# First experts scatter two batches' results by token and choice; attention B reads them plainly; the order of waits at the seams is rearranged

**Trace summary.** The page is one execution under the profiler, slowest core; times in us unless marked ns, Lnnn a source line. Parts: engine busy times, 40 slices in busy tenths (PEclk is TensorE's granted clock), DMA queues, the critical chain, the costliest instruction groups (busy, mean ns, idle before and its releaser), DMA issues. The chain is left out here.

```text
span 1269.3 us, 24595 instructions
## 1 busy us (share of the span) xinstructions
PE 1088.9 (86%) x6892; PEld 809.3 (64%) x6892; DVE 851.1 (67%) x2732; ACT 671.6 (53%) x1875; POOL 618.5 (49%) x750
## 2 busy tenths in 40 slices
PE   4588999999845999967999999999999826899978
PEld 2244455555324999954677777777777625799965
DVE  4565788887344766635867878778676535777758
ACT  2155777666622444423777777786877712344421
POOL 3133456666753000034565677786564744566630
PEclk8688999999966999976999999999999967999989
DMA  3466864553337565521010133131200133655444
GB/s 113 84 193 205 249 191 119 153 164 101 98 139 235 162 177 168 168 80 48 18 34 22 53 99 105 51 116 41 95 26 18 43 120 109 190 158 153 143 174 173
DMA packets 118580, 151.99 MB, mean 120 GB/s; under 512 B 13506, under 2 KB 103358, under 8 KB 117296
## 3 DMA queue, kind: packets, MB, share of 16 engines
q1 hardware_dynamic: 77360, 86.67, 23.0%
q0 software_dynamic: 14944, 37.64, 9.0%
q10 hardware_dynamic: 26144, 26.12, 6.5%
HBM read 78.35 MB, written 76.07 MB: 122 GB/s over the span
## 5 line engine op out<-in xcount | busy, mean ns | idle before, releaser
L1815 PE MATMUL f_experts_ps_g<-f_experts_rows_t,f_experts_stage 128*128 128x128 f32 x1536 | 207.8, 279 | 1.0 <-DVE f_experts_act_t L1885 0.6
L1815 PEld LDWEIGHTS f_experts_ps_g<-f_experts_rows_t,f_experts_stage 128*128 128x128 f32 x1536 | 191.0, 196 | 2.2 <-issue 0.8
L1373 POOL TENSOR_SCALAR g_w<-g_w,b_share 128x256 f32<-128x256 f32 x128 | 132.2, 1033 | 113.2 <-DVE b_share L1649 110.4
L1108 DVE TENSOR_REDUCE a_row_max<-a_ps_m 128x2 bf16<-128x512 f32 (+1 forms) x192 | 129.6, 683 | 52.0 <-PE a_ps_m L880 51.0
L1513 ACT ACTIVATE g_w<-b_ps_s,b_peak 128x256 f32<-128x256 f32 x256 | 119.0, 470 | 82.9 <-DVE b_peak L1656 82.2
L1009 ACT ACTIVATE a_probs<-a_ps_s 128x512 f32<-128x512 f32 x192 | 113.7, 603 | 80.8 <-PE a_ps_s L848 80.3
L1366 POOL DMA_INDIRECT b_got<-results,g_slot_out x64 | 69.3, 1083 | 172.2 <-POOLq L139 157.7
L815 POOL TENSOR_SCALAR_AFFINE_SELECT a_probs<-a_probs 128x512 f32<-128x512 f32 x128 | 85.8, 678 | 105.9 <-ACT a_probs L1009 105.3
L1860 POOL DMA_INDIRECT chosen<-f_experts_res,f_experts_target x96 | 97.7, 1017 | 71.7 <-issue 47.7
L1412 PE MATMUL b_ps_s<-b_k_t,b_weights_q_t 128*128 128x256 f32 x512 | 132.6, 381 | 0.0
L1841 ACT COPY f_experts_rows_t<-f_experts_ps_t 128x256 f32<-128x256 f32 x192 | 71.4, 372 | 113.9 <-PE f_experts_ps_t L1806 113.6
(11 more groups left out here) (317 smaller groups left out, 2449.4 us busy)
## 6 DMA issues: line engine op xcount, KB each, us to landing
slots_in<-a_zeros ACTq DMA_DIRECT2D x16, 1040.0 KB, 5.8
f_experts_rows<-slots_in SPq DMA_DIRECT2D x96, 130.0 KB, 2.2
f_experts_rows<-slots_in SPq DMA_DIRECT2D x96, 128.0 KB, 2.2
results<-f_experts_res SPq DMA_DIRECT2D x96, 128.0 KB, 2.0
g_w<-a_scratch SPq DMA_DIRECT2D x48, 192.0 KB
g_w<-in_w ACTq DMA_DIRECT2D x4, 2048.0 KB, 9.4
chosen<-b_zeros SPq DMA_DIRECT2D x8, 1024.0 KB, 6.1
store_got<-chosen SPq DMA_DIRECT2D x8, 1024.0 KB, 10.9
```

Of the source, the lines that this page charges most:

```text
L1108: nc.vector.tensor_reduce(row_max[:, c, first:first + reps], ps_m[:, n % 2].rearrange("p (r s) -> p r s", s=(c + 1) * P), AX.X, ALU.max).t ...
L1373: nc.gpsimd.tensor_scalar(probs[:, n % PROBS, 0], probs[:, n % PROBS, 0], share[:, n % SMALL, 0:1], None, ALU.mult).then_inc(p_scaled, 1)
L1815: last = nc.tensor.matmul(ps_g[:, j % 2, half * P:(half + 1) * P], stage[:, j % STAGES, k, half * INNER:(half + 1) * INNER], rows_t[:, j % ...
```

**Old kernel.**

- time, median of 3 runs (lowest, highest): 1270.76 us (1267.73, 1274.75)
- the profiled execution: its time, its span: 1271.08, 1269.3 us
- busy: TensorE, VectorE, ScalarE, GpSimd: 1088.9, 851.1, 671.6, 618.5 us
- TensorE busy in A, first experts, fill of B (553.3 to 598): 307.56 of 390, 152.38 of 163.3, 30.04 of 44.7 us
- TensorE busy in the heads of B (598 to 1012), tail of B (1012 to 1055), second experts (1055 to 1218): 392.03 of 414, 12.01 of 43, 155.37 of 163 us
- gathers of attention B: count, mean of one on GpSimd: 64, 1.08 us

**Computes.**

```python
x = x + attn_a(layernorm(x))     # x: 8 batches x 256 tokens x 256; 32 query heads, 8 key heads of 8, causal
x = x + ffn(layernorm(x))
x = x + attn_b(layernorm(x))     # 16 heads, low-rank q and kv
x = x + ffn(layernorm(x))

def ffn(h):                      # 32 experts, each token chooses 4
    xr = rmsnorm(h, norm_w)
    w, ids = top_k(softmax(xr @ gate_w.T), 4); w = w / w.sum()
    # row of (token, choice) -> its expert's buffer; silu(row @ w13_gate) * (row @ w13_up) @ w2
    routed[token] = sum over the 4 choices of w * expert_row
    return h + routed + (silu(xr @ shared_gate) * (xr @ shared_up)) @ shared_down
```

**Patch.** The routers of both attentions write marks into the rows that they send: A for the first experts at column 256, B for the second experts four columns further. The first experts, besides storing each block, scatter it into a new array `early`, bounded to the first two batches (rows of others fall outside the bound). Attention B loads `early` with four plain DMAs and gathers only the other six batches. Further: in A, the memset of `k_t` is moved behind the first root, the wait for the zeros behind the first slots, T1 of the first batch from slot 12 to slot 8, and the first load of maxima ahead of the next batch's store; slots come before the shared expert's addition; the last but one batch's sends in B stand after the last batch's roots but for two; owners are loaded before the first transpose; and activation tables are loaded ahead by a one-column instruction.

```diff
-DW = D + TOPK
+DW = D + 2 * TOPK
+EARLY = 2
 # Router (A: marks at column D; DeferringRouter, B: marks at D + TOPK)
+    def marked_at(self):
+        return D                      # B: D + TOPK
     def scale(self, dve, b, c):
+        self.nc.vector.tensor_scalar(xin[:, at:at + 1], self.g.const("marks"), float((b * 2 + c) * P * TOPK), None, ALU.add)
...
-            in_=self.xin[:, s, c, 0:D + self.marks(k)], ...
+            in_=self.xin[:, s, c, 0:self.marked_at() + TOPK - k], ...
 # attention A
+        return {**{v: name for v, name in SLOTS_OF.items() if name != "T1"}, 8: "T1"} if t == -1 else SLOTS_OF
...
+                if t == 0:
+                    load_maxima(t, 0)        # before read(T0, t + 1) and the store of parts_t
...
-            nc.gpsimd.memset(k_t[64:KROWS + 1]..., -1.0).then_inc(keys_made, 1)
-            pool.wait_ge(keys_made, 1)
...
                         root(t + 3)
+                        if t == FIRST:
+                            pool.wait_ge(root_ready, 1)
+                            nc.gpsimd.memset(k_t[64:KROWS + 1]..., -1.0).then_inc(keys_made, 1)
+                            pool.wait_ge(keys_made, 1)
...
-            act.wait_ge(zeros_made, 1)
+            act.wait_ge(globals_made, 1)
+            nc.scalar.activation(warm[:], g.minus_half[:], ACT.Exp)
...
                         if v == 19:
+                            router.slots(dve, t - 3)
+                        if v == 21:
                             router.add_shared(dve, t - 3, ...)
-                        if v == 21:
-                            router.slots(dve, t - 3)
 # attention B
+    def combined_at(t, v):
+        i = (t + 2) * 2
+        if t == -2 and v >= 12:
+            return [(v - 10, k) for k in range(TOPK)] if v < 14 else []
+        if not 0 <= t + 2 < B or t == -1:
+            return []
+        return [(i, v)] if v < TOPK else [(i + 1, v - 6)] if 6 <= v < 6 + TOPK else []
+    def sends_at(t, v):
+        if t == B:
+            return {5: (0,), 9: (1,), 12: range(2, 2 * TOPK)}.get(v, ())
+        return (v - 5,) if 5 <= v < 5 + 2 * TOPK else ()
+            for i in range(EARLY * 2):       # SyncE, first of all
+                sp.dma_start(early[:, i], g.early[i * P * TOPK:(i + 1) * P * TOPK].rearrange("(p k) d -> p k d", k=TOPK)).then_inc(early_loaded[i], 16)
...
-                    if v >= 13 and 0 <= t + 3 < B:
+                    if v >= 13 and EARLY <= t + 3 < B:
                         gather((t + 3) * 2, v - 13)   # the other gathers likewise
...
+            nc.scalar.activation(warm[:], g.minus_half[:], ACT.Exp)
             prepare.scalar(act)
...
-                dve.wait_ge(gathered[k], 16 * (i + 1))
+                if i < EARLY * 2:
+                    dve.wait_ge(early_loaded[i], 16)
+                    rows = early[:, i, k]
+                else:
+                    dve.wait_ge(gathered[k], 16 * (i - EARLY * 2 + 1))
+                    rows = got[:, k]
 # both experts
-        width = DW if over else D
+        marked_at = D + TOPK if over else D
+        width = marked_at + TOPK
+        into, bound = (g.chosen, NTOK * TOPK - 1) if over else (g.early, EARLY * T * TOPK - 1)
...
-                    turn(t)
                     if t % RING == 0:
                         owners[t // RING] = table_lap(pe, g.owner, registers, t // RING, E - 1)
+                    turn(t)
...
+            nc.scalar.activation(warm[:], g.minus_half[:], ACT.Silu)
...
-            if over:
-                for j in range(BLOCKS):
-                    scatter(j)
+            for j in range(BLOCKS):
+                scatter(j)
+            for s in range(RING):
+                pool.wait_ge(scattered[s], 16 * LAPS)
+            if wait_next:
+                wait_next(pool)
...
-                if over:
-                    if t >= 2:
-                        aim_at(t - 2)
-                    if 0 <= t - 1 < BLOCKS:
-                        aim(t - 1)
+                if t >= 2:
+                    aim_at(t - 2)
+                if 0 <= t - 1 < BLOCKS:
+                    aim(t - 1)
```

More of the change, by code:

```diff
@@ L294, in over_at @@
         return self.over[:]
-    def marks(self, k):
-        return 0
+    def marked_at(self):
+        return D
     def vector(self, dve):
@@ L303, in vector @@
         self.nc.vector.memset(self.before[:, 0, 0], 0.0).then_inc(self.begun, 1)
+        at = self.marked_at()
+        self.nc.vector.memset(self.xin[:, :, :, at + 1:], -1.0)
+        if at > D:
+            self.nc.vector.memset(self.xin[:, :, :, D:at], 0.0)
     def statistics(self, dve, b, c):
@@ L351, in scale @@
         dve.wait_ge(self.rrms_ready, b + 1)
-        xin = self.xin[:, b % 2, c, 0:D]
-        self.nc.vector.scalar_tensor_tensor(out=xin, in0=xin, scalar=self.rrms[:, c:c + 1], in1=self.g.norm_w[:],
+        xin, at = self.xin[:, b % 2, c], self.marked_at()
+        self.nc.vector.tensor_scalar(xin[:, at:at + 1], self.g.const("marks"), float((b * 2 + c) * P * TOPK), None, ALU.add)
+        self.nc.vector.scalar_tensor_tensor(out=xin[:, 0:D], in0=xin[:, 0:D], scalar=self.rrms[:, c:c + 1], in1=self.g.norm_w[:],
                                             op0=ALU.mult, op1=ALU.mult).then_inc(self.xin_ready, 1)
@@ L414, in send @@
             out=self.g.slots_in, out_offset=bass.IndirectOffsetOnAxis(ap=self.slot_in[:, s, c, k:k + 1], axis=0),
-            in_=self.xin[:, s, c, 0:D + self.marks(k)], in_offset=None, bounds_check=E * CAP - 1, oob_is_err=False).then_inc(self.sent[s], 16)
+            in_=self.xin[:, s, c, 0:self.marked_at() + TOPK - k], in_offset=None, bounds_check=E * CAP - 1, oob_is_err=False).then_inc(self.sent[s], 16)
     def all_sent(self, pool):
@@ L490, in over_at, with marked_at @@
         return self.g.over[:, b * 2:b * 2 + 2]
[L492 to L506, removed]
+    def marked_at(self):
+        return D + TOPK
     def store_turned(self, sp, b, read):
@@ L659, in attention_a, with slots_of @@
     FIRST, LAST = -3, B + 4
-    order = [(t, name) for t in range(FIRST, LAST) for v, name in SLOTS_OF.items() if 0 <= t - BEHIND[name] < B]
+    def slots_of(t):
+        return {**{v: name for v, name in SLOTS_OF.items() if name != "T1"}, 8: "T1"} if t == -1 else SLOTS_OF
+    order = [(t, name) for t in range(FIRST, LAST) for v, name in sorted(slots_of(t).items()) if 0 <= t - BEHIND[name] < B]
     bank_of = {(name, t - BEHIND[name]): n % 2 for n, (t, name) in enumerate(order)}
@@ L665, in work_at @@
     def work_at(t, v):
-        if v not in SLOTS_OF:
+        if v not in slots_of(t):
             return None, None
-        b = t - BEHIND[SLOTS_OF[v]]
-        return (SLOTS_OF[v], b) if 0 <= b < B else (None, None)
+        b = t - BEHIND[slots_of(t)[v]]
+        return (slots_of(t)[v], b) if 0 <= b < B else (None, None)
     def slot_before(t, v):
@@ L694, in attention_a @@
         w_qkv, w_o, zeros = m.sb("w_qkv", [P, KD, WQKV]), m.sb("w_o", [P, KD, D]), m.sb("zeros", [P, DW])
+        warm = m.sb("warm", [P, 1])
         ident_b, future_b = m.sb("ident_b", [P, P], BF16), m.sb("future_b", [P, P], BF16)
@@ L777, in _ @@
                     load_queries(t + 1, 0)
-                if 0 <= t < B:
+                if 0 < t < B:
                     load_maxima(t, 0)
@@ L787, in _ @@
         def _(pool):
-            nc.gpsimd.memset(k_t[64:KROWS + 1].rearrange("p s g t -> p (s g t)"), -1.0).then_inc(keys_made, 1)
-            pool.wait_ge(keys_made, 1)
             def root(b):
@@ L822, in step @@
                         root(t + 3)
+                        if t == FIRST:
+                            pool.wait_ge(root_ready, 1)
+                            nc.gpsimd.memset(k_t[64:KROWS + 1].rearrange("p s g t -> p (s g t)"), -1.0).then_inc(keys_made, 1)
+                            pool.wait_ge(keys_made, 1)
                     if v == 16 and 0 <= t - 2 < B:
@@ L963, in bulk @@
                 n = (t - 1) * 6 + v // 4
+                if n == 0 and v % 4 == 3:
+                    act.wait_ge(zeros_made, 1)
                 if 1 <= t <= 3 and v % 4 == 3 and n < CLEARS:
@@ L1120, in begin @@
                 nc.vector.memset(zeros[:, 0:D], 0.0)
-                nc.vector.memset(zeros[:, D + 1:], 0.0)
-                nc.vector.memset(zeros[:, D:D + 1], float(DROPPED)).then_inc(zeros_made, 1)
+                nc.vector.memset(zeros[:, D + 1:D + TOPK], 0.0)
+                nc.vector.memset(zeros[:, D + TOPK + 1:], 0.0)
+                nc.vector.memset(zeros[:, D:D + 1], float(DROPPED))
+                nc.vector.memset(zeros[:, D + TOPK:D + TOPK + 1], float(DROPPED)).then_inc(zeros_made, 1)
             def step(t):
@@ L1316, in attention_b @@
         ctx_t, got = m.sb("ctx_t", [P, 2, T]), m.sb("got", [P, TOPK, D])
+        early = spare.rearrange("p (i k d) -> p i k d", i=EARLY * 2, k=TOPK)
+        early_loaded = [m.sem(f"early_loaded{i}") for i in range(EARLY * 2)]
+        warm = m.sb("warm", [P, 1])
```

(68 more changed lines are left out.)

**Predicted.** Single chains were taken to set the end in fills and seams, TensorE in the experts. The terms 6.2 + 4.5 + 4.5 + 1.5 - 4 = 12.7 us gave about 1258 us, 1250 to 1267 in 8 cases of 10.

**After the run.** New time over old: 0.9947, so faster.

The changed kernel takes 1263.60 us (median of 8 runs, 1258.79 to 1269.69) against 1270.22 us for the kernel before (8 runs): 0.9947 of it, with a 95% interval of 0.9922 to 0.9971. A second set of ten runs gave 0.995 (0.9919 to 0.9982). It is faster by about 6.6 us, half of the 12.7 that were forecast, and inside the range of 1250 to 1267. Ratios and intervals here are as the record has them; the quotient of two medians can differ from them by a tenth of a per cent. The profiled execution took 1262.2 us, its span is 1260.5 us.

A forecast was written before the change was run, and what follows sets the result against it.

The forecast's parts named there:

- The start of A: Start of attention A: earlier transposes, a lighter first normalisation and an earlier maxima load save 6.2 us together.
- the first term: Start of A: with T1 moved up, the first batch's store leaves at 26.2 instead of 29.44 us, about 3.2 us.
- the third term: Start of A: loading the maxima earlier gives about 1 us.
- Loading the owner table before the first turn and marking the slots earlier: Starts of both expert stages: these two moves give about 1.5 us.
- The first experts: First experts: scatter free at steady pace, 2.7 us lost while relocation runs, about 1 at the end; loss 4 us.
- The fill of B: Fill of attention B: without gathers the preparation's last copy becomes the limit, 3 us; with two smaller terms about 4.5.
- The second chain: Fill of attention B, second chain: a gain of 0.5 us.
- The table load's 1.3: Fill of attention B: 1.3 us gained for the exponential's table load.
- The end of B: Last heads of B to second experts: one send before each root instead of three saves about 4.5 us.
- The forecast way to the other side: First experts: scatters spaced 1.76 us hold all 96 blocks, 20 us more, ending near 1275 us; slower was given 0.06.

**Why the prediction was right, and which of its terms were off.**

The main cause of the measured 6.6 us is the moved waits, not the scatter. With the moves alone the kernel took 1263.56 us, 0.9954 of before, and with scatter and plain loads alone 1273.81 us, 1.0025 of before, slower. Two of the moves were undone by themselves. With the order of the sends at the end of B put back the kernel took 1268.21 us, 0.9986 of before, and its trace lost 4.1 us at that place. With the shared expert's addition put back ahead of the slots it took 1264.99 us, 0.9958 of before, no difference from the full change. The start of A brings some 5 us to the first experts' first load (388.4 us in the mean of six executions with the early start, 393.3 of two without it); how much of the whole each move there brings was not tested. The scatter costs the first experts and their end about 4 us.

- The start of A was given 6.2 us: 3.2 for earlier transposes, 2 for taking the memset, the zeros and a table load out of the first normalisation, 1 for an earlier load of maxima. The mechanism was right. In the trace the first batch's store followed its last parts by 2.2 us instead of 5.5, so the first term is exact, and those parts were ready 0.8 us earlier (up to 2.4 in other executions). From the first product to the first scores it took 25.0 us instead of 26.2, near the third term. What the prediction had no term for is the way from the store to the first product, 11.9 us instead of 15.8: the queries were now asked for at 31.65 us, before ScalarE's queue asks for the gate weights at 35.73, and no longer behind them (35.47 and 34.56 before). That this order is the reason was not tested by itself. So the first product came 8.0 us earlier. But the step that carried these microseconds on to the end of A was not argued and failed: in six executions with the early start the last scores came at 339.5 us in the mean (337.3 to 343.3), in two without it at 340.7 and 344.7. About 3 of the 8 us are left. Two waits are new and were measured: TensorE waits 1.8 to 3.9 us for the second batch's queries, which it did not before, and three times 0.66 us for a bank of its results that the moved addition still reads. In the execution that ended A at 343.3 us, TensorE waited 11.1 us for loads of maxima and 3.2 for queries, against 8.2 and 2.0 in the one that ended it at 337.4: some 4 us of what sets them apart. The rest of the spread was not explained.
- Loading the owner table before the first turn and marking the slots earlier were given 1.5 us together. From A's last scores to the first experts' first load it took 48.3 to 48.8 us with the slots ahead of the addition and 50.4 to 50.7 without, about 2 us, which the bank wait takes back. The owner table shows nothing: from an expert stage's first load to its first gated rows it took 8.3 and 5.8 us before, 8.4 and 6.2 after.
- The first experts were given a loss of 4 us (2.7 while VectorE also relocates, 1 at the end). Right: they took 152.0 to 153.4 us in six executions with the scatter against 150.3 and 150.5 without, and their end 5.1 against 3.6. The steady pace did not suffer, as the second experts had shown.
- The fill of B was given 4.5 us: 3 up to the first turn, where the preparation's last copy was to replace the gathers as the limit, 0.5 in the second chain and 1.3 for the exponential's table load (together 4.8). The first turn came 1.6 to 3.1 us earlier after the stage's start and now waits for that copy, as argued. The second chain gained 0.3 us with the scatter and plain loads alone, near its term. The table load's 1.3 did not show: with the moves alone, the table loaded ahead and the gathers kept, B was 0.9 us longer to its last statistics, not shorter. What the prediction left out is TensorE's granted clock: the second half took 24.9 or 28.1 us with the same program as that clock was 0.73 or 0.56, and all of B gained 4.8 to 6.5 us in three executions and nothing in two (467.8 us against 467.6). So the 4.5 lies between two outcomes, for a reason that the prediction did not have.
- The end of B was given 4.5 us, for two roots that no longer stand behind three sends each. From the last statistics to the next stage's first load the trace had 5.8 us less. Putting the sends back alone cost 4.1 us of that, 2.0 at the first root and 2.1 at the second, and the whole kernel about 5 us.
- The forecast way to the other side, that the scatters hold all 96 blocks of the first experts at a slower pace and cost 20 us, did not happen: 16 blocks took 25 us in the steady part, as before.
- Up to the second experts' last result the first trace had gained 13.8 us, near the 12.7 forecast; that is luck, since a second execution had gained 6.4. The last block then took 46.95 us instead of 42.3, because TensorE ran 16 us of it at half clock instead of 6.4. The prediction had no term for it. In the second execution the block took 43.5 us, and A was the stage that lost.

Why the measured gain is half of the sum: the terms were added as if every stage kept its old length once it began earlier. In A it did not, and where TensorE's clock fell, in the fill and in the last block, two executions of one program differ by 3 to 7 us, so that one trace's sum is not the median's. The forecast time held because its range of 17 us was wide enough for this.

**What to carry to other kernels.**

Work on a queue that is issued in order (here sends on GpSimd) delays every small computation behind it: put what a chain waits for ahead of what only has to be done by the end of the stage. Earlier starts are worth what is left of them at the end of the stage, so look there, and not at the first instruction. Replacing gathers by scatters in the stage before moves the work instead of removing it: here 96 scatters cost the experts and their end about 4 us to save a fill 2, and whether the stage behind the fill kept that hung on the granted clock.

**What the runs showed of the hardware.**

- At the last seam TensorE stood still for 4.2 us, and its granted clock fell from 1.00 to 0.50; with products that nothing reads in that place it stayed at 1.00. How long it then was at half differed between two executions of the same program: 16.0 and 12.0 us of the last block, which took 46.95 and 43.5 us. The Trainium skill, in "TensorE: Matmul & The Clock Gate", Part 1, says that the slow state is the default and that activity releases it. These traces agree with that: 0.50 after the stand, 1.00 again after work.
- A scatter whose rows mostly fall outside its bound (two batches of eight are inside) costs GpSimd as much as a full one: 0.97 us here and in the second experts before, for the same 128 rows.
- The row of an indirect DMA ends before its data has landed: with the scatter alone the last scatters' rows are 0.97 us long, and the profile has them landed 2.2 us after their issue. The Trainium skill says so in "Perfetto Trace Analysis", section "DMA Instruction — SWDGE (GPSIMD)": the profiler's end is that of descriptor generation. The trace agrees.
